# Products with the values issued for two steps at a time in a fused two-layer cross-attention kernel

**Profiler page.** The page is one execution under the profiler, slowest core; times in us unless marked ns, Lnnn a source line. Parts: engine busy times, 40 slices in busy tenths (PEclk is TensorE's granted clock), DMA queues, the critical chain, the costliest instruction groups (busy, mean ns, idle before and its releaser), DMA issues.

```text
span 159.2 us, 3060 instructions; the slowest of 8 cores (155.5 to 159.2 us)
## 1 busy us (share of the span) xinstructions
PE 143.0 (90%) x866; PEld 85.9 (54%) x866; DVE 98.9 (62%) x217; ACT 83.7 (53%) x158; POOL 36.1 (23%) x35
## 2 busy tenths in 40 slices
PE   5489899959999999989999878699999999999993
PEld 1146378734445544664555554355545465479792
DVE  5313977837998548675865269779898135412662
ACT  0714375998847684327891347177585930121820
POOL 7170000000000594100001019999900000100000
PEclk9999999999999999999999999999999999999999
DMA  3927989980000000000000000000000000000001
GB/s 72 247 94 231 287 263 325 328 194 0 0 4 0 0 4 0 0 2 0 2 4 0 0 0 0 4 0 0 4 4 0 0 4 0 2 0 4 0 0 66
DMA packets 3439, 8.53 MB, mean 54 GB/s; under 512 B 768, under 2 KB 1280, under 8 KB 2912
## 3 DMA queue, kind: packets, MB, share of 16 engines
q1 hardware_dynamic: 2704, 7.49, 16.3%
q10 hardware_dynamic: 720, 0.85, 1.8%
HBM read 8.08 MB, written 0.26 MB: 52 GB/s over the span
## 4 chain that ended last, share of the span: by engine, by line
PE 73%; DVE 9%; issue 7%; DMA 4%; ACT 4%; POOL 0%; DVEq 0%; SPq 0%; ACTq 0%; POOLq 0%
PE PS L977 12%; PE PS L990 10%; PE PS L946 9%; PE PS L866 5%; PE PS L858 5%; DMA ctxT_s<-ctxT 4%; PE PS L897 4%; PE PS L1213 4%; PE PS L887 3%; PE PS L959 3%; PE PS L1244 3%; PE PS L915 2%; PE PS L1092 2%; DVE mneg L612 2%; PE PS L1001 2%
## 5 line engine op out<-in xcount | busy, mean ns | idle before, releaser
L612 DVE TENSOR_REDUCE mneg<-PS 128x1 f32<-128x512 f32 x64 | 41.8, 687 | 10.6 <-PE PS L946 9.4
L946 PE MATMUL PS<-KS,QS 128*128 128x512 f32 x64 | 27.4, 443 | 1.9 <-DVE QS L603 1.6
L977 PE MATMUL PS<-QS,KS 128*128 128x512 f32 x64 | 24.3, 430 | 3.6 <-ACT KS L371 1.4
L858 PE MATMUL PS<-idle 128*128 128x512 bf16 x82 | 22.1, 407 | 1.9 <-DVE idle L542 1.9
L338 ACT ACTIVATE QS<-PS 64x512 fp32r<-64x512 f32 (+1 forms) x22 | 13.0, 590 | 13.7 <-PE PS L959 11.1
L393 ACT ACTIVATE prob<-PS 128x512 f32<-128x512 f32 x32 | 16.5, 607 | 5.3 <-PE PS L977 5.3
L977 PEld LDWEIGHTS PS<-QS,KS 128*128 128x128 f32 x64 | 11.1, 187 | 12.7 <-issue 11.9
L393 ACT ACTIVATE hid<-PS 128x512 f32<-128x512 f32 x32 | 17.3, 619 | 0.8 <-PE PS L977 0.4
L946 PEld LDWEIGHTS PS<-KS,QS 128*128 128x128 f32 x64 | 11.6, 188 | 9.2 <-issue 7.7
L858 PEld LDWEIGHTS PS<-idle 128*128 128x128 bf16 x82 | 7.9, 102 | 10.9 <-issue 5.1
L265 POOL TENSOR_TENSOR rs<-rs,mhalf 128x2 f32<-128x2 f32 x4 | 2.8, 700 | 48.1 <-DVE rs L557 48.1
(11 more groups left out here) (153 smaller groups left out, 220.6 us busy)
## 6 DMA issues: line engine op xcount, KB each, us to landing
W<-ffn_w SPq DMA_DIRECT2D x2, 1024.0 KB, 14.7
w1f<-ffn_w SPq DMA_DIRECT2D x1, 1024.0 KB, 7.6
w2f<-ffn_w SPq DMA_DIRECT2D x1, 1024.0 KB, 9.9
ctxT_s<-ctxT SPq DMA_DIRECT2D x2, 256.0 KB, 7.3
wo_s<-wo SPq DMA_DIRECT2D x2, 256.0 KB, 10.8
BRf<-ranks_out SPq DMA_DIRECT2D x1, 480.0 KB, 16.9
X<-x SPq DMA_DIRECT2D x1, 256.0 KB, 4.4
wk_s<-wk ACTq DMA_DIRECT2D x1, 256.0 KB, 4.7
```

What stands on the lines that cost most here:

```text
L612: V.tensor_reduce(mneg[:, g % 2, j // 2, qt, col:col + 1], PS[:, s1_bank(layer, PIECES * g + QT * j + qt)[0], :], AX.X, ALU.max, negate=Tr ...
L858: mm(PS[:, bank, 0:cols], idle[:, 0:P], idle[:, 0:cols], start=True, stop=True)
L946: mm(PS[:, bank, :], QS[:, GH * g + j, qt * P:(qt + 1) * P], KS[:, 2 * g + j // 2, :], start=True, stop=True).then_inc(s1_full, 1)
L977: mm(PS[:, S2_BANKS[i % len(S2_BANKS)], :], KS[:, 2 * g + pr, tt * P:(tt + 1) * P], QS[:, GH * g + 2 * pr:GH * g + 2 * pr + 2, :].rearrang ...
```

**Old kernel.**

| what | value |
|---|---|
| time, median of 3 | 160.75 us (159.39 to 161.32) |
| profiled execution: its own time, span of its slowest core | 160.72 us, 159.2 us |
| granted TensorE clock | tenths of full speed 9 (90% or more) in all 40 slices |
| TensorE products (PE) busy | 143.0 us, 90% |
| VectorE (DVE) busy | 98.9 us, 62% |
| ScalarE (ACT) busy | 83.7 us, 53% |
| maxima on VectorE (L612) | 64, mean 687 ns |
| exponentials on ScalarE (L393) | 64, mean 607 and 619 ns |
| scores for the maxima on TensorE (L946) | 64, 27.4 us busy |
| scores for the exponential on TensorE (L977) | 64, 24.3 us busy |
| products with the values (L990) | 256 records, 10.2 and 9.7 us busy |

**Task.**

```python
x = x + tanh(g_xattn[0]) * L0_xattn(layernorm(x), ctx, Wq, Wkv, Wc)
x = x + tanh(g_ffn[0])   * L0_ffn(layernorm(x), w1, w2)      # quantised linear layers, gelu
x = x + tanh(g_xattn[1]) * L1_xattn(layernorm(x), ctx, ctx, Wq, bq, Wk, bk, Wv, bv, Wo, bo)
x = x + tanh(g_ffn[1])   * L1_ffn(layernorm(x), W1, b1, A1, B1, R1, W2, b2, A2, B2, R2)
# each attention, per head:
scores = (q / sqrt(16)) @ k.T          # 512 queries x 512 keys
y = softmax(scores) @ v
```

**Modification.**

`times_v` is no longer called in each step for the step before. On even steps it is called for the two steps before, one right after the other; on odd steps not at all. After the last step it is called for the last two steps instead of the last one. Nothing is computed differently, and no buffer or wait is changed.

```diff
                     if tt == 2 and g < GROUPS - 1:
                         transpose_maxima(layer, g + 1)
-                    if s > 0:
-                        times_v(layer, *divmod(s - 1, NT))
+                    if s > 0 and s % 2 == 0:
+                        for before in (s - 2, s - 1):
+                            times_v(layer, *divmod(before, NT))
                     if tt == 1 and g > 0:
                         transpose_products(layer, g - 1)
                     if layer == 0 and s == W_STEP:
...
                     if tt == NT - 1 and g < GROUPS - 1:
                         for pr in range(2):
                             score_for_exp(layer, g + 1, 0, pr)
-                times_v(layer, GROUPS - 1, NT - 1)
+                for tt in (NT - 2, NT - 1):
+                    times_v(layer, GROUPS - 1, tt)
                 for t in range(QT):
                     output(layer, t, 0)
                 transpose_products(layer, GROUPS - 1)
```

**Effect.** Run time went up by 0.9%.

| | before | after |
|---|---|---|
| time, median of 7 | 160.96 us (159.39 to 161.32) | 162.16 us (161.71 to 162.83) |
| ratio, 95% interval | | 1.009 (1.0052 to 1.0129) |
| profiled execution, span of its slowest core | 160.72 us, 159.2 us | 162.56 us, 161.0 us |
| TensorE products busy | 143.0 us | 142.0 us |
| products with the values busy (L990) | 10.2 + 9.7 us | 8.6 + 8.5 us |

The changed kernel is 1.2 us slower, by 0.9%. TensorE's products with the values did become cheaper, by 2.8 us of busy time (19.9 to 17.1), and VectorE has almost no more work than before (98.9 and 99.4 us).

What follows compares the result with a forecast made beforehand. TensorE was taken to set the pace, VectorE close behind: 2.5 us saved in both layers by TensorE alone, cut by VectorE to about 0.9 us in layer 1 plus 0.3 us in layer 0, 1.2 us; 159.6 us, range 158.0 to 161.4.

Steps and rivals of the forecast that it cites:

- TensorE sets the pace, VectorE is close behind: Attention steps: TensorE busy for all of a 7.50 us stretch in layer 1, VectorE for 6.75 us.
- A pair costs 1.13 us, 0.21 us less than two lone calls: Products with the values: a pair takes 0.10 + 0.46 + 0.57 us, two lone calls 1.34 us.
- VectorE at its limit gives back part of the gain, which leaves 0.3 to 0.4 us for each group in layer 1: Layer 1 steps still computing maxima: TensorE waits for a bank, so 0.3 to 0.4 us is gained per group.
- Close to nothing in the first half of layer 0, 0.3 us gained in the layer: Layer 0: VectorE is full in the first half, so almost no gain there; 0.3 us gained in the layer.
- The last steps gain 0.2 to 0.4 us: Last steps of layer 1: some 0.2 to 0.4 us gained.
- The other side: Pairs where VectorE sets the pace: it idles 0.4 us in each, some ten lose 0.2 us net, giving 162.5 us.

**Why the prediction was wrong.**

The forecast was 159.6 us (158.0 to 161.4), 1.2 us faster; the kernel became 1.2 us slower. The main cause: VectorE and TensorE, both nearly full, come to wait for each other in turn. A pair, two calls of `times_v` one right after the other, keeps TensorE for about 1.0 us without a score for VectorE to read, and VectorE runs dry beside it. Then VectorE has to take its maxima in a row, only two banks of scores can lie ahead of it, and TensorE waits for it to catch up, so that the next pair starts late. In layer 1 the stretch up to the last maximum grew from 18.13 to 19.11 us with VectorE's work unchanged at 15.6 us; VectorE's idle time grew by 1.0 us. With a third bank for these scores in layer 1 (and one bank fewer for the exponentials) TensorE's waits for maxima in the stretch were gone, and pairing made it 0.21 us shorter. With the maxima taken over half the keys, so that VectorE had 10.9 us of work there, pairing made it 0.47 us shorter.

- **TensorE sets the pace, VectorE is close behind: right.** In the kernel before TensorE was busy for 18.11 of the 18.13 us up to the last maximum of layer 1, VectorE for 15.61 us.
- **A pair costs 1.13 us, 0.21 us less than two lone calls: right as the price of one pair.** In the changed kernel a pair starts 0.33 us after the score ahead and the next score 1.00 us later; beyond the 0.22 us that the score takes itself, that is 1.11 us. The four products of a call sit on 32 columns each, the scores on the whole array, and what a pair saves is one change of array form in and one out: 0.10 us more on entering, and 0.57 us to a score behind a call against 0.46 us to a second call. The Trainium skill, TensorEngine Tiling (Array Packing), section Key Properties, says that a change of tiling mode drains TensorE. The trace agrees, with these 0.10 and 0.11 us. Adding the 0.21 us up over the pairs was too much even where TensorE alone decided: with half the maxima, TensorE busy throughout, the four pairs up to the last maximum of layer 1 saved 0.47 and not 0.84 us.
- **VectorE at its limit gives back part of the gain, which leaves 0.3 to 0.4 us for each group in layer 1: the step that failed.** It counted VectorE's busy time (6.75 us of a group's 7.50) and took what was left as room. But busy time tells what an engine takes only while it always has something to read. Between two copies of the sums a group of four steps took 8.10 us after the change (113.53 to 121.63 us) and 7.49 us before (112.18 to 119.67 us): 0.6 us lost where 0.3 to 0.4 us gained was written. The waits of VectorE that did it in that one group are 0.39 us ahead of a maximum and 0.64 us ahead of the copy of the sums, against 0.33 us and next to nothing (0.06 us) before; TensorE, which had waited for no maximum, waited 0.24 us for one in that group and issued its next scores about 0.30 instead of 0.22 us apart.
- **Close to nothing in the first half of layer 0, 0.3 us gained in the layer: wrong in sign.** Its stretch up to the last maximum grew from 17.99 to 18.41 us, and TensorE got three new waits in it, 0.26 and 0.32 us for maxima and 0.32 us for ScalarE's exponentials.
- **The last steps gain 0.2 to 0.4 us: roughly halved.** The exponentials behind the last maximum got 0.3 us later in each layer, since a call that had stood where TensorE has nothing else to do until the maxima are placed now stands behind the next scores; the products behind the last exponential give back 0.4 us. The net is about 0.1 us gained in each layer. With the pair that does this, the products of steps 10 and 11, alone put into the kernel before, the exponentials took 0.3 us longer in each layer and the kernel's time did not move (160.9 us, ratio 1.000).
- **The other side was named with its mechanism and nearly its size.** It said that VectorE would idle 0.4 us in each pair, 0.2 us net in some ten pairs, 162.5 us. Beside the four pairs up to the last maximum of layer 1 VectorE idled 0.50, 0.29, 0.39 and 0.64 us, where in the kernel before its waits for scores and for the copy were 0.57, 0.25, 0.33 and 0.06 us. The time was 162.16 us, with about 1.4 us lost up to the last maxima (0.42 + 0.98). It had been given too little weight: its own arithmetic, two banks holding 1.3 us of maxima against 1.13 us for the pair and then the wait for fresh scores, was never carried through step by step.

What stays open: how much of the loss in layer 0 comes of its two banks. With the maxima over half the keys pairs made its stretch shorter too (16.76 to 16.57 us), so VectorE's load matters there, but the third bank was tried in layer 1 alone, and one of the three new waits there is for ScalarE. In layer 1 up to about 0.2 us of what the third bank gave back may come from the exponentials' banks, which changed with it.

**What to carry to other kernels.**

Before two pieces of work are joined to save a changeover on the busiest engine, lay the block's length against what lies ahead of the second-busiest engine: banks ahead times its time for one. Here VectorE needs 0.65 us for a bank and has two banks, 1.3 us; a block of 1.0 us and the first score behind it (0.39 us) are more than that, and instead of 0.2 us gained a pair lost 0.25 us (0.98 us over four pairs). Take this as a warning sign and not as a rule that gives the time: with three banks VectorE still idled 0.4 us beside a pair, and what the third bank took away was above all TensorE's waiting afterwards. So follow one whole group of steps, one by one, through the block and through the catching up.

In this kernel, where two engines that are 86% and 100% busy feed each other through two buffers, the order of issue mattered more than the sum of the work. And look at what surrounds a piece of work before it is moved: a call taken out of a place where TensorE had nothing else to do made the exponentials 0.3 us later and gave back only 0.2 us behind them, and a third call put into such a place cost 0.31 us there.

**What the runs showed of the hardware.**

- Behind a score that had to wait for its bank the next one starts 0.30 to 0.31 us later (119.12 to 119.43 us, 119.72 to 120.02 us in the changed kernel) instead of 0.22 to 0.23 us, and the record of the score that waited is 0.47 instead of 0.39 us long. So TensorE's busy time contains some 0.08 us for each such score. Whether that comes on top of the wait or is a part of it, no run separates.
- A maximum over 512 keys takes 0.69 us alone and two in a row 1.29 us; over 256 keys it takes 0.42 us. Half the elements are 61% of the time.
- Within one execution of the kernel before or of the changed one the cores, their clocks at 0.989 or more, go through the stages with exponentials within 0.05 us of each other but start them up to 4 us apart. So a stage counted from its own first instruction shows 0.2 us where the kernel's time (159.39 to 161.32 us over 7 runs) doesn't.
